# A new beginning for a transformer layer on eight cores: x in two transfers, one chain for its deviations, another order of the first 100 steps

**Profiler page.** One profiled execution on the slowest core, in us unless ns is written; L12 is line 12 of the kernel. 1 busy time (PEld: TensorE's weight loads), 2 busy tenths in 40 slices (PEclk: granted clock), 3 DMA queues, 4 the chain that ended last, 5 costly groups with the idle time before them and its releaser, 6 DMA issues.

```text
span 304.8 us, 5451 instructions; the slowest of 8 cores (302.4 to 304.8 us)
## 1 busy us (share of the span) xinstructions
PE 290.2 (95%) x1812; PEld 262.6 (86%) x1812; DVE 227.4 (75%) x478; ACT 186.7 (61%) x385; POOL 171.0 (56%) x197
## 2 busy tenths in 40 slices
PE   7169999999999999999999999999999999999995
PEld 8049999998888989898989898989898989898994
DVE  0877865668787958787878786858686868586775
ACT  1158554656765758576756676677667666666651
POOL 1484652535958695829581958195819471746010
PEclk9756999999999999999999999999999999999999
DMA  6961011045546253625362535253725261415201
GB/s 84 364 224 71 1 37 34 1 110 133 137 118 187 78 142 106 178 53 150 88 191 55 150 87 173 68 135 103 179 66 129 79 163 43 124 45 153 54 3 69
DMA packets 23916, 33.28 MB, mean 109 GB/s; under 512 B 4560, under 2 KB 20304, under 8 KB 23632
## 3 DMA queue, kind: packets, MB, share of 16 engines
q1 hardware_dynamic: 21648, 25.58, 30.9%
q0 software_dynamic: 2240, 7.34, 9.1%
HBM read 12.72 MB, written 0.52 MB: 43 GB/s over the span
## 4 chain that ended last, share of the span: by engine, by line
PE 87%; POOL 4%; DVE 3%; DMA 2%; issue 1%; ACT 1%; DVEq 0%; SPq 0%; ACTq 0%
PE ps L451 83%; DMA xin_or_acc_y<-x 2%; PE ps L579 2%; POOL up_or_pT L390 2%; DVE xin_or_acc_y L746 1%; POOL w_lo L390 1%; DVE stats L719 1%; PE ps L545 1%; PE ps L467 1%; POOL tmp L319 0%; DVE rstd L325 0%; ACT up_or_pT L600 0%; POOL w_raw L387 0%; ACT prob_or_up_raw L677 0%; DVE moments L729 0%
## 5 line engine op out<-in xcount | busy, mean ns | idle before, releaser
L390 POOL TENSOR_TENSOR w_lo<-w_raw,w_hi 128x512 fp32r<-128x512 f32 x32 | 41.4, 1296 | 41.6 <-ACT w_hi L600 41.5
L390 POOL TENSOR_TENSOR up_or_pT<-xq_eg_or_moved,up_or_pT 128x512 fp32r<-128x512 f32 (+2 forms) x42 | 41.9, 1021 | 32.6 <-ACT up_or_pT L600 32.5
L806 DVE CUSTOM_DVE_ANT_0 ps<-ps,mask 128x256 f32<-128x256 f32 (+1 forms) x64 | 52.4, 834 | 6.7 <-PE ps L451 5.7
L677 ACT ACTIVATE prob_or_up_raw<-ps,neg_max 128x256 f32<-128x256 f32 (+1 forms) x64 | 50.6, 790 | 9.8 <-DVE neg_max L806 9.8
L390 POOL TENSOR_TENSOR up_or_pT<-down_or_moved,up_or_pT 128x512 fp32r<-128x512 f32 (+2 forms) x42 | 42.2, 1019 | 18.0 <-ACT up_or_pT L600 17.9
L600 ACT ACTIVATE qk_hi<-ps 128x512 fp32r<-128x512 f32 x48 | 28.7, 598 | 32.3 <-PE ps L451 30.9
L761 DVE TENSOR_TENSOR qk_lo<-ps,qk_hi 128x512 fp32r<-128x512 f32 x32 | 22.0, 688 | 25.0 <-ACT qk_hi L600 25.0
L451 PE MATMUL ps<-xT_lo,w_hi 128*128 128x512 f32 x96 | 38.3, 399 | 0.7 <-DVE xT_lo L754 0.7
L451 PE MATMUL ps<-xT_hi,w_hi 128*128 128x512 f32 x96 | 38.4, 400 | 0.0
L451 PE MATMUL ps<-xT_hi,w_lo 128*128 128x512 f32 x96 | 38.3, 399 | 0.0
L451 PE MATMUL ps<-w_lo,xT_hi 128*128 128x256 f32 x128 | 37.4, 292 | 0.0
(11 more groups left out here) (100 smaller groups left out, 665.5 us busy)
## 6 DMA issues: line engine op xcount, KB each, us to landing
xq_eg_or_moved<-blocks_or_down_raw SPq DMA_DIRECT2D x128, 80.0 KB, 2.4
down_or_moved<-blocks_or_relu SPq DMA_DIRECT2D x112, 80.0 KB, 2.1
w_raw<-w POOLq DMA_DIRECT2D x28, 256.0 KB, 3.6
xin_or_acc_y<-x SPq DMA_DIRECT2D x4, 256.0 KB, 7.7
w_raw<-w SPq DMA_DIRECT2D x4, 256.0 KB, 11.6
prob_or_up_raw<-up_w SPq DMA_DIRECT2D x1, 1024.0 KB, 10.2
blocks_or_down_raw<-down_w SPq DMA_DIRECT2D x1, 1024.0 KB, 13.3
xin_or_acc_y<-x_own SPq DMA_DIRECT2D x1, 512.0 KB, 3.0
```

Of the source, the lines that this page charges most:

```text
L390: return pool.tensor_tensor(dst, raw, high.bitcast(F32), ALU.subtract)
L677: act.activation(prob_at(i), sc_cols(i), ACT.Exp, bias=neg_max[:, at:at + 1], scale=-1.0, accum_out=prob_sum[:, at:at + 1]).then_inc(s_exp, 1)
L806: dve.tensor_tensor_reduce(out=sc_cols(i), in0=sc_cols(i), in1=mask[:, S - 2 * P * (i + 1):S], scale=1.0, scalar=MASKED, op0=ALU.add, op1= ...
```

**Timings so far.**

- time, median of 3: 307.15 us
- the profiled execution: time, span of its slowest core: 306.64 us, 304.8 us
- busy share of the span: PE, DVE, ACT, POOL: 95%, 75%, 61%, 56%
- what PE waited for longest: scaled x: 8.0 us in 3 waits, the longest 6.4 us
- granted TensorE clock, first five slices of 7.6 us (tenths): 9 7 5 6 9
- chain that ended last: PE: 87%

**Computes.**

```python
x = L0_attn_hidden_states                     # (4, 1024, 256)
xn = _layernorm(x, axis=-1)
x = x + _L0_attn_ref(xn, Wq, Wk, Wv, Wo) + _L0_ffn_ref(xn, gate_w, up_w, down_w, expert_weight, ln_gamma, ln_beta)
# attention: 16 heads of 128, causal, softmax(q k^T / sqrt(128)) v, then Wo
# feed-forward:
logits = xn @ gate_w                          # 8 experts
scale = top_k(logits, 2).sum()
y = square(relu(xn @ up_w)) @ down_w + (xn @ expert_weight) * scale
y = layernorm(y) * ln_gamma + ln_beta
```

**Patch.** x comes in two transfers of 512 KB, then the weights of v and of the first head's q and k. VectorE takes the statistics of all eight tiles and makes all deviations in one chain with nine waited links (a start value and two steps, the first of higher order); GpSimd no longer takes part. Six tiles are scaled by VectorE and two by ScalarE. TensorE turns x in pairs of tiles (both column halves in one bank), after 20 more warm-up transposes that wait for the moments. The copies of x's own rows go from ScalarE to four transfers. The square of the feed-forward is made from PSUM and ReLU's output, and a bank comes free after it. The weight splits of the beginning name their engine. The first 100 steps come in another order.

```diff
 PROLOGUE = [
-    ("norm", 0, 0, None), ("split", 0, 0, None), ("split", 5, 0, None), ("xturn", 0, 0, 4), ("xturn", 0, 1, 5),
-    ("norm", 1, 0, None), ("split", 4, 0, None), ("split", 5, 1, None), ("split", 5, 2, None), ("split", 5, 3, None),
-    ("qk", 0, 0, 4), ("xturn", 0, 2, 6), ("xturn", 0, 3, 7), ("split", 6, 0, None), ("up", 0, 0, 5), ("own", 0, 0, None),
...
+    ("norm", 0, 0, None), ("scale", 0, 3, "dve"), ("scale", 0, 4, "dve"), ("scale", 0, 2, "dve"), ("scale", 0, 1, "dve"),
+    ("split", 2, 0, "dve"), ("scale", 0, 5, "dve"), ("split", 0, 0, "pool"), ("scale", 0, 7, "dve"), ("scale", 0, 0, "act"),
+    ("scale", 0, 6, "act"), ("xturn", 0, 0, 6), ("xturn", 0, 1, 5), ("split", 5, 0, "pool"), ("split", 5, 1, "pool"), ("xturn", 0, 2, 1),
+    ("xturn", 0, 3, 7), ("v", 0, 0, 4), ("qk", 0, 0, 5), ("qk", 0, 1, 3), ("up", 0, 0, 1), ("split", 5, 2, "dve"), ("split", 4, 0, "dve"),
+    ("split", 5, 3, "pool"), ("hid", 0, 0, None), ("v", 0, 1, 6), ("qk", 0, 2, 7), ("up", 0, 1, 1), ("split", 1, 0, "pool"),
...
+        def deviations(engine, link, ts):
+
+            r, t, u = rstd[:, ts], tmp[:, ts], tmp2[:, ts]
...
+            engine.tensor_scalar(halved[:, ts], moments[:, ts, 1], EPS, -0.5, ALU.add, ALU.mult)
+            link(engine.tensor_scalar(shifted[:, ts], moments[:, ts, 1], EPS, None, ALU.add))
+            link(engine.tensor_scalar(r.bitcast(I32), shifted[:, ts].bitcast(I32), -0.5, RSQRT_GUESS, ALU.mult, ALU.add))
+            link(engine.tensor_tensor(t, r, halved[:, ts], ALU.mult))
+            link(engine.tensor_tensor(t, t, r, ALU.mult))
+            engine.tensor_scalar(halved[:, ts], halved[:, ts], 1.5 ** 3, None, ALU.mult)
+            link(times_sum(shifted[:, ts], t, 5.0 / 3.0, t))
+            link(times_sum(r, shifted[:, ts], 1.25, r))
+            link(engine.tensor_tensor(t, r, halved[:, ts], ALU.mult))
+            link(engine.tensor_tensor(t, t, r, ALU.mult))
+            return times_sum(r, t, 1.5 ** 2, r)
...
-            sp.dma_start(xin[:, 0:2, :], x[:, 0:2, :]).then_inc(s_x[0], 16)
-            sp.dma_start(xin[:, 2:4, :], x[:, 2:4, :]).then_inc(s_x[1], 16)
+            for i in range(2):
+                sp.dma_start(xin[:, QT * i:QT * (i + 1), :], x[:, QT * i:QT * (i + 1), :]).then_inc(s_x[i], 16)
+            sp.dma_start(w_raw[:, PART_V, :], w[0, PART_V]).then_inc(s_first[PART_V], 16)
             sp.dma_start(w_raw[:, 0, :], w[0, 0]).then_inc(s_first[0], 16)
-            sp.dma_start(xin[:, 4:6, :], x[:, 4:6, :]).then_inc(s_x[2], 16)
-            sp.dma_start(xin[:, 6:8, :], x[:, 6:8, :]).then_inc(s_x[3], 16)
...
+            for dst, src in ((xq_hi, xT_hi), (xq_lo, xT_lo)):
+                sp.wait_ge(s_xtlo, QT)
+                for k in range(KT):
+                    own = src[:, k, :].rearrange("p (u o j) -> p u o j", o=2, j=BLOCK)[:, :, 0, :]
+                    sp.dma_start(dst[:, k, :].rearrange("p (u j) -> p u j", j=BLOCK).bitcast(F32), own.bitcast(F32)).then_inc(s_xq, 16)
...
-                elif kind == "norm" and n == 1:
-                    pool.wait_ge(s_moments, 2)
-                    deviations(pool, link, slice(QT, NT)).then_inc(s_rstd, 1)
...
+            pe.wait_ge(s_moments, 1)
+            for _ in range(WARM_AGAIN):
+                pe.transpose(bank(0, 0, P), ident[:, :], ident[:, :])
...
-                    for r in range(4):
-
-                        pe.wait_ge(s_xn, 4 * (i // 2) + r + 1)
-                        mm = pe.transpose(bank(where, r * P, P), xin[:, 4 * (i // 2) + r, (i % 2) * P:(i % 2 + 1) * P], ident[:, :])
+                    for a in range(2):
+                        by, count = made_by("scale", 0, 2 * i + a)
+                        pe.wait_ge(s_xn if by == "dve" else s_xn_act, count)
+                        for k in range(KT):
+                            mm = pe.transpose(bank(where, (k * 2 + a) * P, P), xin[:, 2 * i + a, k * P:(k + 1) * P], ident[:, :])
...
+                    act.activation(xin[:, i, :], xin[:, i, :], ACT.Identity, bias=offset[:, i:i + 1], scale=rstd[:, i:i + 1]).then_inc(s_xn_act, 1)
...
-                    dve.tensor_tensor(relu[:, 2 + j % 2, :], relu[:, j % 2, :], relu[:, j % 2, :], ALU.mult).then_inc(s_sq, 1)
+                    dve.scalar_tensor_tensor(out=relu[:, 2 + j % 2, :], in0=bank(where), scalar=0.0, in1=relu[:, j % 2, :], op0=ALU.max, op1=ALU.mult).then_inc(s_sq, 1)
```

More of the change, by code:

```diff
@@ L30 @@
 RSQRT_GUESS = float(0x5F3759DF)
-NEWTON = 3
 BANK = 512
@@ L41 @@
 WARM_UP = 44
+WARM_AGAIN = 20
 POOL_LO = tuple(range(TAIL))
@@ L64 @@
 PROLOGUE = [
-    ("norm", 0, 0, None), ("split", 0, 0, None), ("split", 5, 0, None), ("xturn", 0, 0, 4), ("xturn", 0, 1, 5),
-    ("norm", 1, 0, None), ("split", 4, 0, None), ("split", 5, 1, None), ("split", 5, 2, None), ("split", 5, 3, None),
-    ("qk", 0, 0, 4), ("xturn", 0, 2, 6), ("xturn", 0, 3, 7), ("split", 6, 0, None), ("up", 0, 0, 5), ("own", 0, 0, None),
-    ("up", 0, 1, 4), ("qk", 0, 1, 1), ("hid", 0, 0, None), ("qk", 0, 2, 7), ("up", 0, 2, 2), ("hid", 0, 1, None),
-    ("expert", 0, 0, 0), ("hid", 0, 2, None), ("expert", 0, 1, 6), ("up", 0, 3, 2), ("expert", 0, 2, 4), ("hid", 0, 3, None),
@@ new lines @@
+    ("up", 0, 2, 5), ("hid", 0, 1, None), ("exp", 0, 0, None), ("expert", 0, 0, 3), ("scores", 0, 0, None), ("up", 0, 3, 6),
+    ("expert", 0, 1, 1), ("expert", 0, 2, 7), ("scores", 0, 1, None), ("hid", 0, 2, None), ("split", 6, 0, "pool"), ("v", 0, 2, 6),
+    ("v", 0, 3, 3), ("up", 1, 0, 5), ("exp", 0, 1, None), ("hid", 0, 3, None), ("qk", 1, 0, 4), ("up", 1, 1, 6), ("exp", 0, 2, None),
+    ("hid", 1, 0, None), ("hid", 1, 1, None), ("expert", 0, 3, 5), ("flip", 0, 0, None), ("scores", 0, 2, None), ("flip", 0, 1, None),
@@ new lines @@
+    ("down", 0, 0, 7), ("down", 0, 1, 6), ("up", 1, 2, 7), ("up", 1, 3, 5), ("hid", 1, 2, None), ("hid", 1, 3, None),
+    ("scores", 0, 3, None), ("exp", 0, 3, None), ("flip", 0, 2, None), ("flip", 0, 3, None), ("qk", 1, 1, 1), ("qk", 1, 2, 7),
+    ("down", 1, 2, 3), ("weights", 1, 0, None), ("scores", 1, 0, None), ("scores", 1, 1, None), ("weights", 1, 1, None),
+    ("exp", 1, 0, None), ("exp", 1, 1, None), ("qk", 2, 0, 4), ("scores", 1, 2, None), ("scores", 1, 3, None), ("exp", 1, 2, None),
@@ new lines @@
+    ("qk", 2, 1, 4), ("exp", 1, 3, None), ("flip", 1, 0, None), ("flip", 1, 1, None), ("flip", 1, 2, None), ("flip", 1, 3, None),
+    ("qk", 2, 2, 1), ("down", 1, 3, 6), ("beta", 0, 0, None), ("part", 0, 0, None), ("part", 0, 1, None), ("weights", 2, 0, None),
+    ("qk", 3, 0, 3), ("exp", 2, 0, None), ("part", 0, 2, None), ("scores", 2, 0, None), ("exp", 2, 1, None), ("scores", 2, 1, None),
+    ("flip", 2, 0, None), ("flip", 2, 1, None), ("qk", 3, 1, 7), ("part", 0, 3, None), ("part", 0, 4, None), ("pv", 0, 0, None),
@@ L84 @@
+    ("scores", 2, 2, None), ("fin", 0, 0, None), ("part", 0, 5, None), ("weights", 1, 2, None), ("exp", 2, 2, None), ("pv", 0, 1, None),
+    ("pv", 0, 2, None), ("qk", 3, 2, 7), ("scores", 2, 3, None), ("exp", 2, 3, None), ("pv", 0, 3, None), ("flip", 2, 2, None),
+    ("flip", 2, 3, None),
 ]
@@ L196, in layer_kernel @@
         moments = sb("moments", [P, NT, 2])
-        rstd, shifted, halved, tmp = (sb(n, [P, NT]) for n in ("rstd", "shifted_variance", "negated_half_of_it", "tmp"))
+        rstd, shifted, halved, tmp, tmp2 = (sb(n, [P, NT]) for n in ("rstd", "shifted_variance", "negated_half_of_it", "tmp", "tmp2"))
+        offset = sb("negated_mean_by_rstd", [P, NT])
         top8, top2 = sb("top8", [P, QT, 8]), sb("top2", [P, QT])
@@ L204, in bank @@
             return ps[:, b * BANK + lo:b * BANK + lo + n]
-        s_x = [sem(f"x_loaded{i}") for i in range(4)]
+        s_x = [sem(f"x_loaded{i}") for i in range(2)]
         s_eg, s_upraw, s_downraw = sem("eg_loaded"), sem("up_loaded"), sem("down_loaded")
@@ L215, in layer_kernel @@
         s_const = sem("constants_made")
-        s_moments, s_rstd = sem("moments_made"), sem("rstd_made_by_pool")
+        s_moments, s_rstd, s_offset = sem("moments_made"), sem("rstd_made"), sem("offset_made")
         s_eghi, s_eglo, s_uphi, s_uplo, s_dnhi, s_dnlo = (sem(n) for n in ("eg_hi", "eg_split", "up_hi", "up_split", "down_hi", "down_split"))
         s_uplo_pool = sem("up_split_by_pool")
-        s_xn, s_xt, s_xthi, s_xtlo, s_xq = (sem(n) for n in ("xn_made", "x_turned", "xT_hi_made", "xT_lo_made", "xq_made"))
+        s_xn, s_xn_act, s_xt, s_xthi, s_xtlo, s_xq = (sem(n) for n in ("xn_made", "xn_made_by_act", "x_turned", "xT_hi_made", "xT_lo_made", "xq_moved"))
         s_ex, s_exread = sem("expert_done"), sem("expert_read")
@@ L291, in lo_count, with made_by @@
             return sum(lo_by_pool(h, k) == lo_by_pool(n, kt) for h in range(n + 1) for k in range(TAIL) if (h, k) <= (n, kt))
+        def made_by(kind, n, i):
+            where = next(step[3] for step in STEPS if step[:3] == (kind, n, i))
+            before = STEPS[:[step[:3] for step in STEPS].index((kind, n, i)) + 1]
```

(118 more changed lines are left out.)

**Outcome.** Faster: a run takes 2.3% less time than it did.

The changed kernel took 300.4 us (median of 4 runs, 300.01 to 300.89) against 307.15 before: 6.75 us less, a ratio of 0.977 with a 95% interval of 0.9751 to 0.979. Medians here are of executions in the faster of two states; those in the slower one, where one die shows a lower clock (340.66 us for the kernel before, 334.01 us for one variant), are left out. The time lies in the predicted range (299.3 to 304.8). The class that had been given the larger chance, within 2%, was not the one that came.

A forecast was written before the change was run, and what follows sets the result against it. TensorE was taken as the bound, starved of normalised x until 24.5 us, then a row of products. Earlier start 6.5, product already done -1.45, clock +1.0, new waits -1.0: about 5 us gained, so 302.0 us, range 299.3 to 304.8.

The forecast's parts named there:

- The class that had been given the larger chance: Whole kernel: a time within 2% of the kernel before, chance 0.64; slower by over 2% had 0.03.
- The step on GpSimd's chain: Layer norm: TensorE waits for x's second half, scaled only from 18.9 us after slow small GpSimd operations, which the change removes.
- The start: Beginning of TensorE's unbroken row of products: fed from about 18 us instead of 24.5, 6.5 us won.
- The statistics of x: Layer norm: x landed by 9.2 us, then four more statistics at 0.38 us; with eight aggregates 11.5 us.
- a collision of 1 us with a GpSimd split: Layer-norm chain: nine links at some 0.2 us plus one collision, like that which made a link 1.15 us, end at 14.3.
- The product that the old order had already done (1.45 us at full clock): Before the unbroken row: one product done by 20.2 us in the old order, 2.9 us at half clock, counted as 1.45 lost.
- the half clock before (1.9 us): Old kernel, 25 to 30 us: mean clock 0.67, which with the half microsecond before it cost about 1.9 us.
- New waits: Denser beginning: weight splits, hidden-layer splits and copies of x's own rows compete with running products; 1.0 us taken off.
- The clock: First products on TensorE: the second warm-up saves 1.0 of the about 1.9 us lost to low clock.
- The sum: Whole kernel: 6.5 - 1.45 + 1.0 - 1.0, about 5 us gained.

**Why the prediction came near, and where its steps were off.**

- **Main cause: the second half of x comes early.** Before, TensorE ran without a break only from 24.5 us (22.8 to 24.8 on the eight cores); in the changed kernel it starts at 15.1 to 16.6 us. What does it is that all eight tiles are scaled in one go right behind the chain, before GpSimd begins its splits, and turned at once. On a base of 298.87 us (the changed kernel with the copies of x's own rows on ScalarE), scaling and turning tiles 4 to 7 later, beside GpSimd's first splits, cost 5.74 us (304.61), though the one chain, v's products ahead and the second warm-up stayed. On one core (2) the way from the first product to the end grew by 6.2 us (285.8 against 279.6), and the trace shows 5.8 of them: two stops of TensorE of 3.2 us in all, 1.3 us for the eight transposes that now stand behind the first product, and half clock behind the stops (six products took 2.7 us in place of 1.4). No run separates the lateness from the collision with GpSimd. The trace points to the collision: three tiles took 4.45 us in place of 1.05, because one started at 17.5 and ended at 20.70, right behind two GpSimd splits. At 0.35 us a tile, an estimate, the three would have been done by 17.3, ahead of their turning at 18.78. The other 2.7 us of the base's 8.4 were not taken apart further; they hold the chain, the second warm-up, v's products ahead and the feed-forward's square made from PSUM.
- **The step on GpSimd's chain was the wrong reason.** The prediction blamed the late second half on the slow chain of small operations on GpSimd, and counted its removal as what frees TensorE. The kernel before with only that removed (one chain on VectorE, x in two transfers, old order) took 305.12 us against 307.17: 2.05 of the 6.75 us. The deviations were ready, but the tiles still waited their turn on VectorE and then took 4.33 us for four beside GpSimd. On four of its cores a further stop of 0.8 to 0.9 us, behind a VectorE square of 4.74 us beside a GpSimd split, hid some of the gain. The prediction counted 0.35 us a tile for the scaling in the new order without saying what runs beside it. That came true because the new order puts GpSimd's splits behind it.
- **The start was put at about 18 us and was 15.1 to 16.6 (median 16.3).** Two terms were too large. The statistics of x were put to end at 10.7 us (the whole of x landed at 9.2, then four more tiles); they ended at 9.0 to 10.5, median 10.1, and only on one core did VectorE wait for the second half of x. The chain was given a collision of 1 us with a GpSimd split; there was none, because GpSimd's first split now starts only at 15.1 us, and nine links took 1.96 us (9.71 to 11.67, core 7) in place of 2.8. Scaling (0.35 us a tile) and low parts (0.64 us) were nearly as in the trace of the kernel before. Together some 1.7 us.
- **The product that the old order had already done (1.45 us at full clock) and the half clock before (1.9 us)** fit, though no run shows either alone: from first product to end the kernel of 298.87 us, which waits for no transfer on the way, needs 279.6 us on a core at full clock, and the kernel before needed 279.5 to 280.4 from the start of its row, 280.3 on its slowest core; -1.45 + 1.9 makes 0.45 of that 0.7.
- **New waits were put at 1.0 us and cost 1.53.** It is one stop of TensorE, 0 to 2.2 us by core, ahead of the first expert product, for the four transfers that copy x's own rows. With ScalarE making these copies the kernel took 298.87 us. On the core with the longest stop a lower clock afterwards cost 1.7 us more, and so two of the three cores that started first ended last.
- **The clock was put at 1.0 us saved of 1.9; at the first products all of it was saved,** since the changed kernel shows a clock of 1.00 there. But the second warm-up, the 20 transposes that wait for the moments, has no worth in the kernel as changed: without it 300.24 us, the same, with a stop of at most 0.8 us in place of 2.2. It is worth 1.56 us (300.43 against 298.87) only once the stop is taken away. On the same core the clock was 0.59 and 0.56 of full between 12 and 20 us without the transposes and 1.00 with them. The transposes do not hold it on every core: from 12 to 16 us it was 0.60 and 0.62 on two other cores with them, and 0.57 on one core of the changed kernel. The page TensorE: Matmul & The Clock Gate of the Trainium skill (Part 1: The HAM clock gate) says that an idle TensorE is throttled to half its clock and that activity releases the throttle. The trace agrees where the transposes held the clock.
- **The sum.** 5.05 us predicted, + 1.7 (start) + 0.9 (clock) - 0.5 (waits) = 7.1, against 6.75 measured. It sets the start on the slowest core before (24.5) against the median after; with the medians of both (23.9 and 16.3) it gives about 6.5. The range held with the wrong reason for the late second half, and that is luck in part: the sum followed the new order's own steps, and its errors were of both signs. Faster by over 2%, given 0.33, came because the statistics of x, the chain and the clock had each been priced too dear.

**What to carry to other kernels.**

Put work that two engines slow each other in (here VectorE's scaling and GpSimd's splits) one behind the other where a third engine waits for it, and look at who runs beside a row that takes three times its usual time before blaming the chain ahead of it. An improvement that shows nothing may stand before a wait that swallows it: take the wait away and try again, as with the second warm-up, 0 us with the stop and 1.56 without. Moving the copies from ScalarE to transfers cost 1.53 us here, where other transfers were still under way: count when they land, not only what the engine saves.

**What the hardware showed that was not expected.**

- VectorE's scaling of a tile (SBUF to SBUF; SBUF is the core's working memory) took 0.35 us a tile alone. Beside GpSimd's subtractions it went at their pace: in the kernel before, three tiles of the second half took 1.35 to 1.40 us each beside splits of 1.3 us, and the fourth, behind the last split, 0.40 us; with the second half scaled late, one tile stood 3.16 us and ended right behind two splits. The old kernel's square on VectorE (SBUF to SBUF) took 4.74 us beside a GpSimd split of 4.62 us, and 0.69 us where no split was under way when it started. VectorE's subtractions that read PSUM (where TensorE's results land) kept their time (a low part of q or k took 0.69 us in the midst of GpSimd's splits, and 0.69 on average over the kernel). SBUF — State Buffer of the Trainium skill (Who interferes with whom) says that VectorE in a two-port mode and GpSimd lock each other out of a shared port pair for whole instructions. The trace agrees in that the tiles come through as GpSimd's splits end; in which mode the scaling runs, no row shows.
- x in four transfers was ready as early as in two, but the kernel was 2.4 us slower (302.79 us). The growth shows in the stop before the expert's product, 2.35 to 3.9 us on the three slowest cores in place of at most 2.2, which points to a later landing of the copies of x's own rows. Why they land later stays open.
- The four transfers of x's own rows, 1 MB in all from SBUF to SBUF, took 11 us from the first issue (17.6 us) to the product that waits for them (28.85 us, core 7), with the transfer engines at a share of 0.87 and 0.97 in the windows from 20 to 30 us. Other transfers ran beside them, so no rate of theirs can be given.
